# Second layer's output taken from the down-projection's PSUM in one pass, with its other part prepared by GpSimd and the last store split by rows

### What is the reference?

```python
def _layer(x, ...):
    ...                                  # local attention
    x = x + o @ wo                       # x_attn
    h = shift_token(x)                   # half the channels shifted by one token
    h = layernorm(h) ; h = h @ w1 + b1
    a, g = jnp.split(h, 2, axis=-1)
    x = x + (a * gelu(g)) @ w2 + b2      # c_down, x_ffn
    return x
...
h = _layernorm(x) * (1 + cb) + sb
x = x + gb * _L0_ffn_ref(h, ...)         # DEPTH = 2 layers; the output, o_comp
```

### What does the change do?

`x_ffn` of the second layer reads the product from PSUM, multiplies it by the gate and adds it to `X1`, in two passes of 64 partitions. `X1` has by then been given `X * gate` by a new GpSimd step, `o_pre`, which stands at the end of GpSimd's order. `o_comp` is gone. The last sequence's store is made of two stores of 64 partitions each, released one after the other.

```diff
 "vector":
-        c_lo.7 o_comp.0 c_act0.6 x_ffn.5 c_act2.6 c_act1.6 o_comp.1 c_act0.7 c_act2.7 c_act1.7 x_ffn.6 o_comp.2
-        x_ffn.7 o_comp.3""",
+        c_lo.7 c_act0.6 x_ffn.5 c_act2.6 c_act1.6 c_act0.7 c_act2.7 c_act1.7 x_ffn.6 x_ffn.7""",
 "gpsimd":
-        s_norm0.7 c_root.5 c_root.6 c_root.7""",
+        s_norm0.7 c_root.5 c_root.6 c_root.7 o_pre.0 o_pre.1 o_pre.2 o_pre.3""",

 SyncE
-            for b in range(SEQS):
-                sp.wait_ge(sig["o_comp"], b + 1)
+            for b in range(SEQS - 1):
+                sp.wait_ge(sig["x_ffn"], SEQS + b + 1)
                 sp.dma_start(outT[:, cols(b)], X1[:, cols(b)]).then_inc(sig["out_stored"], 16)
-            sp.wait_ge(sig["out_stored"], 16 * SEQS)
+            for half in range(2):
+                rows, last = slice(64 * half, 64 * half + 64), cols(SEQS - 1)
+                sp.wait_ge(sig["x_ffn"], UNITS + half)
+                sp.dma_start(outT[rows, last], X1[rows, last]).then_inc(sig["out_stored"], 16)
+            sp.wait_ge(sig["out_stored"], 16 * (SEQS + 1))

 VectorE
             def residual_ffn(u):
                 dve.wait_ge(sig["c_down"], u + 1)
                 product, x = residual("c_down", u)
-                v.tensor_tensor(x, product, x, ALU.add).then_inc(sig["x_ffn"], 1)
-
-            def output(b):
-                dve.wait_ge(sig["x_ffn"], UNITS - SEQS + b + 1)
-                for rows, x in halves(b):
+                if u < SEQS:
+                    v.tensor_tensor(x, product, x, ALU.add).then_inc(sig["x_ffn"], 1)
+                    return
+                b = u - SEQS
+                dve.wait_ge(sig["o_pre"], 3 * b + 3)
+                for o in range(2):
+                    rows = slice(64 * o, 64 * o + 64)
                     x1 = X1[rows, cols(b)]
-                    last = v.scalar_tensor_tensor(x1, x, mod[rows, 5, b:b + 1], x1, ALU.mult, ALU.add)
-                last.then_inc(sig["o_comp"], 1)
+                    last = v.scalar_tensor_tensor(x1, product[rows, o:o + L], mod[rows, 5, b:b + 1], x1, ALU.mult, ALU.add)
+                    if u == UNITS - 1 and o == 0:
+                        last.then_inc(sig["x_ffn"], 1)
+                last.then_inc(sig["x_ffn"], 1)

 GpSimd
+            def output_before(b):
+                x = X[:, b, 0:L + 1]
+                if b:
+                    pool.wait_ge(sig["o_pre"], 3 * b)
+                pool.wait_ge(sig["mod_set"], 6)
+                pool.wait_ge(sig["x_attn"], SEQS + b + 1)
+                pool.wait_ge(sig["c_rows"], SEQS + b + 1)
+                g.tensor_scalar(x, x, mod[:, 5, b:b + 1], None, ALU.mult).then_inc(sig["o_pre"], 1)
+                pool.wait_ge(sig["o_pre"], 3 * b + 1)
+                pool.wait_ge(sig["b_xh"], b + 1)
+                for rows, x in halves(b):
+                    x1 = X1[rows, cols(b)]
+                    g.tensor_tensor(x1, x1, x, ALU.add).then_inc(sig["o_pre"], 1)
```

More of the change, by code:

```diff
@@ L1176, in _ @@
                     "c_xn": c_normalised,
-                    "x_ffn": residual_ffn, "o_comp": output}
+                    "x_ffn": residual_ffn}
             for k in (1, 2):
@@ L1332, in b_residual_h @@
                 g.tensor_tensor(x1, x1, scan_work(u)["rstd"], ALU.add).then_inc(sig["b_xh"], 1)
-            step = {"consts_set": consts, "mod_set": modulation, "b_rstd0": b_row_root, "c_root": c_root, "b_g": b_gated, "qk_clip": clip, "qk_na": newton_a, "qk_nb": newton_b, "qk_nc": newton_c, "rot_set": rotation_tables, "b_xh": b_residual_h, "wq_lo": wq_low, "h_lo": h_low}
+            step = {"o_pre": output_before, "consts_set": consts, "mod_set": modulation, "b_rstd0": b_row_root, "c_root": c_root, "b_g": b_gated, "qk_clip": clip, "qk_na": newton_a, "qk_nb": newton_b, "qk_nc": newton_c, "rot_set": rotation_tables, "b_xh": b_residual_h, "wq_lo": wq_low, "h_lo": h_low}
             for t in range(TILES):
```

### What does the profiler show before the change?

The page is one execution under the profiler, slowest core; times in us unless marked ns, Lnnn a source line. Parts: engine busy times, 40 slices in busy tenths (PEclk is TensorE's granted clock), DMA queues, the critical chain, the costliest instruction groups (busy, mean ns, idle before and its releaser), DMA issues. The chain is left out here.

```text
span 193.6 us, 5644 instructions; the slowest of 8 cores (192.3 to 193.6 us)
## 1 busy us (share of the span) xinstructions
PE 180.3 (93%) x1960; PEld 144.2 (74%) x1960; DVE 168.8 (87%) x343; ACT 150.7 (78%) x461; POOL 123.3 (64%) x149
## 2 busy tenths in 40 slices
PE   7989995997889999999999999899999999999992
PEld 5676673695668778798787886787888888887970
DVE  2488999999999989998799999799599998857895
ACT  4279899878987997998896983999999889581520
POOL 2044949769998999788326678999898830511100
PEclk9999999699999999999999999999999999999999
DMA  4796540200001101120000000211000201000011
GB/s 98 156 305 179 220 160 4 54 5 0 0 3 31 28 2 29 32 54 3 0 2 3 0 3 2 58 26 30 3 0 20 44 19 39 2 3 0 3 54 54
DMA packets 4909, 8.37 MB, mean 43 GB/s; under 512 B 1041, under 2 KB 2706, under 8 KB 4882
## 3 DMA queue, kind: packets, MB, share of 16 engines
q1 hardware_dynamic: 4594, 7.89, 15.1%
q10 hardware_dynamic: 288, 0.13, 0.4%
HBM read 5.40 MB, written 0.52 MB: 31 GB/s over the span
## 5 line engine op out<-in xcount | busy, mean ns | idle before, releaser
L769 ACT ACTIVATE prob<-ps,nmax 128x128 f32<-128x128 f32 x128 | 45.0, 400 | 1.7 <-DVE nmax L1049 1.7
L1320 POOL TENSOR_TENSOR qk_u<-qk_u,rn 128x512 f32<-128x512 f32 x28 | 30.0, 1089 | 2.4 <-DVE qk_u L1092 1.4
L769 ACT ACTIVATION_READ_ACCUMULATOR prob<-ps,nmax 128x1 f32 x128 | 30.9, 241 | 0.0
L1324 POOL TENSOR_TENSOR prob<-prob,lrec 128x1024 f32<-128x1024 f32 x14 | 26.9, 1921 | 5.8 <-DVE lrec L1056 5.8
L1311 POOL TENSOR_TENSOR qk_u<-qk_u,qk_w 128x1024 f32<-128x1024 f32 x10 | 23.8, 2383 | 0.5 <-DVE qk_w L1085 0.5
L1049 DVE TENSOR_REDUCE nmax<-ps 128x8 f32<-128x1024 f32 x16 | 19.4, 1212 | 1.8 <-PE ps L521 1.7
L1036 DVE TENSOR_REDUCE ss<-qk_sq 128x16 f32<-128x1024 f32 x16 | 19.3, 1213 | 1.2 <-ACT qk_sq L705 1.1
L1075 DVE TENSOR_TENSOR qk_u<-ps,rot 128x1024 f32<-128x1024 f32 x16 | 19.4, 1214 | 0.1
L1085 DVE TENSOR_TENSOR qk_w<-ps,rot 128x1024 f32<-128x1024 f32 x16 | 19.3, 1209 | 0.0
L489 PE MATMUL ps<-idf,qk_u 128*128 128x128 f32 x128 | 18.0, 277 | 0.9 <-ACT prob L769 0.8
L705 ACT ACTIVATE qk_sq<-ps 128x1024 f32<-128x1024 f32 x16 | 16.7, 1050 | 2.4 <-PE ps L469 2.4
(11 more groups left out here) (153 smaller groups left out, 506.7 us busy)
## 6 DMA issues: line engine op xcount, KB each, us to landing
V<-V SPq DMA_DIRECT2D x16, 128.0 KB, 2.3
wq<-in_wqkv SPq DMA_DIRECT2D x2, 768.0 KB, 7.4
w1s<-in_w SPq DMA_DIRECT2D x2, 341.0 KB, 12.5
x_row<-in_x SPq DMA_DIRECT2D x4, 128.0 KB, 4.0
X<-in_xT SPq DMA_DIRECT2D x1, 512.0 KB, 6.2
wos<-in_wo SPq DMA_DIRECT2D x1, 512.0 KB, 10.4
outT<-X SPq DMA_DIRECT2D x4, 128.0 KB, 1.8
w2s<-in_w SPq DMA_DIRECT2D x1, 384.0 KB, 10.7
```

What stands on the lines that cost most here:

```text
L769: last = f(prob[:, t, h, :], ps[:, bank_of[f"s_mm{t}", u] + h // 4, o], ACT.Exp, bias=nmax[:, t, h:h + 1], accum_out=lsum[:, t, h:h + 1])
L1320: g.tensor_tensor(x, x, r, ALU.mult).then_inc(sig[f"{'qk'[which]}_unit{t}"], 1)
L1324: g.tensor_tensor(prob[:, t], prob[:, t], lrec[:, t, :].unsqueeze(2).broadcast_to([128, HEADS, 128]), ALU.mult).then_inc(sig[f"s_norm{t}"], 1)
```

### How fast was the old version?

| | us |
|---|---|
| time, median of 3 runs (range) | 195.57 (195.05 to 199.53) |
| the profiled execution's time | 195.39 |
| its span, slowest core (all: 192.3 to 193.6) | 193.6 |
| TensorE matmul busy | 180.3 (93%) |
| VectorE busy | 168.8 (87%) |
| ScalarE busy | 150.7 (78%) |
| GpSimd busy | 123.3 (64%) |

### Did it help?

Run time went up by 2.1%.

The changed kernel took 199.6 us (median of 4 runs, 199.38 to 200.17) where the kernel before took 196.01 us beside it (median of 4, 195.05 to 199.53): a ratio of 1.0208, 95% interval 1.017 to 1.0246. It is slower; whether by more than 2% the interval leaves open. The run of the kernel before at 199.53 us was in a slower state of the chip, and the ratios leave such runs out; without it the median is 195.57 us, and the change costs 4.0 us.

What follows compares the result with a forecast made beforehand. The prediction took TensorE to set the pace around the change, with VectorE only in the tail. Its terms, +2.1 +0.4 -0.7 = +1.8 us, led to 197.4 us, within 196.0 and 198.9.

Steps and rivals of the forecast that it cites:

- TensorE sets the pace, and GpSimd's preparation comes too late for x_ffn.4 and so for c_up0.6 and c_cols.7: Around the change: x_ffn.4 waits for o_pre.0, issued only after c_root.7; c_up0.6 needs bank 6, c_cols.7 needs c_xn.7.
- That delay is 2.1 us: After c_root.7: GpSimd's scaling and two adds take 2.1 us with waits; c_cols.7 starts near 184.2, +2.1 us on the path.
- A longer x_ffn.5 holds back c_up0.7 by 0.4 us: Later on TensorE: x_ffn.5, which frees bank 3 for c_up0.7, is 0.55 us longer, +0.4 us.
- The tail gains 0.6 us in VectorE: At the very end: x_ffn.7 ends near 190.75, 0.6 us before the 191.37 of o_comp.3's passes.
- The halved store gains 0.1 us more: At the last store: the two half stores may give 0.1 us more, making the tail's gain -0.7 us.
- The sum held only waits: Whole change: +2.1 for c_cols.7, +0.4 for c_up0.7 and -0.7 for the tail make +1.8 us.

### Why the prediction missed

**The measured outcome and its main cause.** The changed kernel is 2.1% slower, 199.6 us against 195.6. Behind c_root.7, the last step that both kernels do alike, it takes 17.58 us instead of 13.18. Most of these 4.4 us come from one order: GpSimd's first preparation, o_pre.0, stands last in its queue, behind c_root.7, and VectorE's x_ffn.4 now needs it, with c_xn.7 and c_act1.5 behind it in VectorE's queue and TensorE waiting for all three. VectorE stood still for 2.63 us and TensorE for 2.45. With the first two preparations put two places earlier in GpSimd's queue, into idle time, and nothing else moved, the kernel took 195.7 us (195.1 for the kernel before beside it), and the stretch 13.73 us.

The 4.4 us in parts, by the runs: the wait for the preparation 2.7 (16.44 with TensorE kept busy through it by 20 matmuls, less 13.73 without the wait), TensorE's slow clock after the wait 1.1 (17.58 less 16.44), the store in two halves 0.3 (13.73 less 13.40 with a whole one), and 0.2 for the two passes of VectorE, which cost 0.6 on TensorE's way (13.40 less 12.83 with the steps moved off it) and give 0.35 back at the end.

Point by point:

- **TensorE sets the pace, and GpSimd's preparation comes too late for x_ffn.4 and so for c_up0.6 and c_cols.7.** Right. In the changed kernel both started only when VectorE released them, and giving c_up0.6 a free bank only moved TensorE's stop of 2.9 us to c_cols.7.
- **That delay is 2.1 us.** Too small: c_cols.7 started 4.76 us behind c_root.7 instead of 1.71, so 3.05 us late (on cores where the clock had already fallen up to 5.05 us behind). The scaling and the two adds took 2.52 us with their waits, not 2.1 (0.94 us for the scaling of 257 columns and 0.72 for an add with its start, where rows of 0.54 to 0.86 had been taken). And a condition was overlooked: c_cols.7 takes bank 5 from c_up1.5, which VectorE frees with c_act1.5, one step behind c_xn.7; this added 0.45 us.
- **A longer x_ffn.5 holds back c_up0.7 by 0.4 us.** Right: c_up0.7 began 1.15 us behind the start of c_up2.7 instead of 0.78, with the clock at full rate.
- **The tail gains 0.6 us in VectorE.** Right: VectorE ended 1.05 us behind TensorE's last matmul instead of 1.65.
- **The halved store gains 0.1 us more.** Wrong way round: it cost 0.3 us. With the store put back whole, the part from VectorE's end to the end of the span took 2.22 us instead of 2.52. A half of 64 KB took 2.0 us to land, the whole 128 KB 1.7 to 1.9, its issue took 0.51 to 0.58 us against 0.33 to 0.35, and the second half waits for the same last pass as the whole one would. Why the issue of a half takes longer stays open. The Trainium skill, "DMA: Bandwidth & Descriptors", "Rules for kernel authors", advises against two transfers to disjoint partition halves, as both use the same DMA engines and serialize. The times to landing here agree in that the split gained nothing; whether the halves serialize was not measured apart.
- **The sum held only waits.** This step failed, and with the undersized delay it makes most of the miss: the consequence of the wait was left out. TensorE stood for 2.45 us, and then its clock was granted at 0.50, which is 1.2 GHz, for a part of the stretch on all eight cores of the profiled run. On the slowest core c_down.5's 12 matmuls took 2.04 us instead of 1.52. With 20 matmuls put into the wait, the clock stayed at 1.00 on all eight cores, and 1.1 us came back although the wait was as long as before. Three cores of the kernel with c_up0.6 in a free bank kept the clock through a stop of 2.9 us by themselves and took 16.48 us, 1.1 less than the changed kernel as well. The Trainium skill, "TensorE: Matmul & The Clock Gate", "Part 1: The HAM clock gate", describes a gate that knows half and full rate only and throttles a TensorE that has been idle. The granted clocks of 0.50 and 1.00 and the run with the filled wait agree; the three cores that kept 1.00 show that a stop of this length does not always bring the lower clock.

With the measured sizes the same sum reads +3.05 for c_cols.7, +0.4 for c_up0.7, about +0.15 for first matmuls behind waits (what the kernel with the filled wait shows beyond the other terms), -0.6 for the tail, +0.3 for the store and +1.1 for the clock, which gives 4.4 us, as measured in the stretch. The predicted +1.8 had the wait and its path right, though not the clock behind it, and missed 1.0 in the delay, 0.4 in the store and 1.1 in the clock. The time of the whole kernel rose by 4.0 us, less than 4.4: c_root.7 ended 0.8 us earlier in the profiled run of the changed kernel (median of the cores 178.8 us instead of 179.6), in code that the change does not touch. From one profiled run of each kernel this can't be told from scatter: the same step ended at 178.0 to 182.4 us on the cores of three kernels whose code up to it is the changed kernel's. That is more than some of the parts, so the parts can be told only in the stretch.

### What carries over to other kernels?

Work handed to an idle engine costs what its place in that engine's queue makes it cost: look up when the engine reaches it and who needs the first piece, and not how idle the engine is over the span. When a wait is put on the path of TensorE, count every step that stands behind the waiting one in its queue and every bank that these steps free, and then add a term for the clock, or fill the wait with matmuls. Where runs differ upstream of a change by as much as the change does, compare the stretch behind the last step that both do alike, on every core.

### What did the runs show of the hardware?

- **The same stop does not always cost the same clock.** With c_up0.6 in a free bank TensorE stood 2.9 us on all eight cores. Three cores kept 1.00 and took 16.48 us for the stretch; five fell to 0.50 in parts and took 17.5, 17.8, 17.8, 17.9 and 18.8 us. After the 2.45 us of the changed kernel all eight fell in the profiled run, but in another run one core kept a mean clock of 1.000 and took 195.0 us where the other seven took 196.2 to 197.8. A kernel on eight cores pays for the unluckiest. What decides it is not shown.
- **GpSimd's one-input pass was no cheaper than its two-input one.** The scaling of 128x257 took 939 ns and the add of 64x256 678 ns; on all 128 partitions two-input passes of 256 columns had taken 656 and 858 ns in the kernel before. The Trainium skill, "GPSIMD Engine Reference", "4.1 Engine selection", has one-input operations at roughly line rate and two-input ones about 2x slower than VectorE. VectorE's 128x257 add, which has two inputs, one of them in PSUM, took 421 ns in the kernel before. The one-input pass was 2.2x of that, where the Trainium skill lets one expect a pass about as fast as VectorE's; the two-input add of 678 ns was 1.6x, nearer to what the Trainium skill says.
- **Half the bytes did not land sooner.** 64 KB took 2.0 us from issue to landing, 128 KB 1.7 to 1.9 us.
